# The squares of the keys: from GpSimd to ScalarE

## The edit

The product k*k moves from GpSimd's list to ScalarE's, as an activation with Square, between the silus and the square of the queries. GpSimd keeps only the product q*k, in the own tile. The counts of the two semaphores are adjusted.

```diff
-    sq_act = sig("sq_act", "project", 5, 4)
-    sq_pool = sig("sq_pool", "project", 2, 1)
+    sq_act = sig("sq_act", "project", 6, 5)
+    sq_pool = sig("sq_pool", "project", 1, 0)
...
-        return {"kk": (sq_pool, 1), "qk": (sq_pool, 2), "qq": (sq_act, 1)}[name]
+        return {"kk": (sq_act, 1), "qk": (sq_pool, 1), "qq": (sq_act, 2)}[name]
...
             def squares(j):
-                if not runs("project", j):
+                if not runs("project", j) or not own("project", j):
                     return
                 i = tile("project", j)
                 need(pool, sums, sums.upto(j - 1))
-                k, q = M["k"][:, i % 4, :], M["q"][:, i % 2, :]
-                need(pool, silu, silu.at(j, nth(SILU, j, XK)))
-                pool.tensor_tensor(M["sq"]["kk"][:, :], k, k, ALU.mult).then_inc(Sm["sq_pool"], 1)
-                if own("project", j):
-                    need(pool, silu, silu.at(j, nth(SILU, j, XQ)))
-                    pool.tensor_tensor(M["sq"]["qk"][:, :], q, k, ALU.mult).then_inc(Sm["sq_pool"], 1)
+                need(pool, silu, silu.at(j, max(nth(SILU, j, XK), nth(SILU, j, XQ))))
+                pool.tensor_tensor(M["sq"]["qk"][:, :], M["q"][:, i % 2, :], M["k"][:, i % 4, :], ALU.mult).then_inc(Sm["sq_pool"], 1)
...
+            def square_k(j):
+                if not runs("project", j):
+                    return
+                need(act, sums, sums.upto(j - 1))
+                need(act, silu, silu.at(j, nth(SILU, j, XK)))
+                act.activation(M["sq"]["kk"][:, :], M["k"][:, tile("project", j) % 4, :], ACT.Square).then_inc(Sm["sq_act"], 1)
...
                 silu_of(j, XK)
                 silu_of(j, XQ)
+                square_k(j)
                 square_q(j)
                 take_k(j)
                 take_n(j, 2)
```

## The program it belongs to

```python
q = silu(conv(x @ Wq.T))            # causal convolution over 4 tokens, per channel
k = silu(conv(x @ Wk.T))
v = silu(conv(x @ Wv.T))
v_hat = k @ Wsv.T                   # per head
e = v_hat - v
s = stack(sqrt(sum(e*e)), sum(abs(e)), 1 - cosine(v_hat, v))
beta = sigmoid(mlp_b(s))
amp = mlp_a(s)
r = k / max(norm(k), 1e-12)         # needs sum(k*k)
g = -exp(A_log) * softplus(r * amp + dt_bias)
qn = q * rsqrt(sum(q*q) + 1e-6) * 128 ** -0.5
kn = k * rsqrt(sum(k*k) + 1e-6)     # needs sum(k*k)
for t in tokens:
    S = S * exp(g[t])
    S = S + kn[t] (v[t] - kn[t] @ S) * beta[t]
    o[t] = qn[t] @ S
out = x + (normed(o) * sigmoid(gate)) @ Wo.T
```

## Baseline

| | us |
|---|---|
| time, median of 3 runs (lowest to highest) | 2490.63 (2475.41 to 2519.95) |
| time of the profiled execution | 2468.43 |
| its span, slowest core (all: 2440.0 to 2466.7) | 2466.7 |
| busy TensorE | 2049.7 (83%) |
| busy VectorE | 1769.5 (72%) |
| busy ScalarE | 1473.9 (60%) |
| busy GpSimd | 1026.8 (42%) |

### Its profile

The page is one execution under the profiler, slowest core; times in us unless marked ns, Lnnn a source line. Parts: engine busy times, 40 slices in busy tenths (PEclk is TensorE's granted clock), DMA queues, the critical chain, the costliest instruction groups (busy, mean ns, idle before and its releaser), DMA issues. The chain is left out here.

```text
span 2466.7 us, 97675 instructions; the slowest of 8 cores (2440.0 to 2466.7 us)
## 1 busy us (share of the span) xinstructions
PE 2049.7 (83%) x39440; PEld 1314.3 (53%) x39440; DVE 1769.5 (72%) x4996; ACT 1473.9 (60%) x4872; POOL 1026.8 (42%) x1671
## 2 busy tenths in 40 slices
PE   3958898888788888988788888889788888888688
PEld 2424565555555565555456555556455555555443
DVE  4846778777777778787677777787678877777323
ACT  1355666666656676666567566766567675767211
POOL 1034444544345454445444454445444444444200
PEclk8987898989879898999889898989789898989589
DMA  4000000000000000000000000000000000000101
GB/s 133 1 14 15 3 17 3 16 3 3 17 2 17 2 17 3 17 3 3 18 3 17 3 17 3 17 3 3 17 3 17 3 17 3 17 3 3 72 2 39
DMA packets 16302, 34.82 MB, mean 14 GB/s; under 512 B 2528, under 2 KB 5472, under 8 KB 15456
## 3 DMA queue, kind: packets, MB, share of 16 engines
q1 hardware_dynamic: 15552, 27.10, 3.4%
q10 hardware_dynamic: 288, 1.31, 0.1%
HBM read 26.05 MB, written 2.36 MB: 12 GB/s over the span
## 5 line engine op out<-in xcount | busy, mean ns | idle before, releaser
L1559 DVE TENSOR_TENSOR h_keys<-h_keys,h_decay_up 128x512 f32<-128x512 f32 x384 | 310.0, 807 | 66.2 <-PE h_ps_prods L875 64.0
L792 PE MATMUL h_ps_kv<-yT,wqkv 128*128 128x512 f32 x520 | 321.9, 706 | 11.0 <-PEq L84 5.5
L875 PE MATMUL h_ps_prods<-h_keys 128*32 128x16 f32 (+1 forms) x11776 | 253.7, 200 | 86.8 <-DVE h_keys L1562 49.2
L779 PE MATMUL h_ps_kv<-yT,wqkv 128*128 128x512 f32 x512 | 310.0, 740 | 8.1 <-ACT h_keys L1109 5.1
L875 PEld LDWEIGHTS h_ps_prods<-h_keys 128*32 128x32 f32 x11776 | 200.7, 120 | 204.8 <-issue 108.3
L702 POOL TENSOR_TENSOR h_del<-h_u,h_del 128x512 f32<-128x512 f32 x64 | 105.6, 1650 | 465.0 <-DVE h_del L1499 465.0
L665 POOL TENSOR_TENSOR h_sq_kk<-h_keys 128x512 f32<-128x512 f32 x64 | 92.6, 1447 | 282.9 <-ACT h_keys L1117 282.9
L1108 ACT COPY h_raw<-h_ps_kv 128x512 f32<-128x512 f32 x128 | 75.2, 587 | 206.3 <-PE h_ps_kv L779 150.8
L1393 DVE SCALAR_TENSOR_TENSOR h_v<-h_raw,h_convw,h_v 128x512 f32<-128x512 f32 x192 | 164.5, 857 | 37.9 <-ACT h_v L1109 34.9
L1393 DVE SCALAR_TENSOR_TENSOR h_keys<-h_raw,h_convw,h_keys 128x512 f32<-128x512 f32 x192 | 161.4, 841 | 20.7 <-ACT h_keys L1109 18.8
L684 POOL TENSOR_TENSOR h_hid<-h_feat,w 128x256 f32<-128x256 f32 x192 | 131.5, 685 | 103.8 <-DVE h_feat L1439 90.6
(11 more groups left out here) (238 smaller groups left out, 5387.5 us busy)
## 6 DMA issues: line engine op xcount, KB each, us to landing
wqkv<-in_wq SPq DMA_DIRECT2D x17, 256.0 KB, 2.7
wqkv<-in_wk SPq DMA_DIRECT2D x17, 256.0 KB, 3.0
wqkv<-in_wv SPq DMA_DIRECT2D x17, 256.0 KB, 4.1
yT<-in_wo SPq DMA_DIRECT2D x1, 4096.0 KB, 14.3
f_x<-in_x SPq DMA_DIRECT2D x3, 1024.0 KB, 8.3
ffn_w<-in_ffn_w SPq DMA_DIRECT2D x1, 1024.0 KB, 5.4
bwT_kept<-bwT SPq DMA_DIRECT2D x1, 1024.0 KB, 4.0
x<-in_x SPq DMA_DIRECT2D x1, 1024.0 KB, 14.8
```

Of the source, the lines that this page charges most:

```text
L779: mm = pe.matmul(out[:, :], M["wqkv"][:, n % 2, x, t * P:(t + 1) * P], M["yT"][:, t, i * TT:(i + 1) * TT], start=(t == 0), stop=(t == sh.k ...
L792: mm = pe.matmul(PS["kv"][:, :], M["wqkv"][:, n % 2, XK, t * P:(t + 1) * P], M["yT"][:, t, i * TT:(i + 1) * TT], start=(t == 0), stop=(t = ...
L875: mm = pe.matmul(out, M["k"][:, i % 4, u * P + rows.start:u * P + rows.stop], right[:, :, u * per + first:u * per + first + n, 1, :], star ...
L1559: dve.tensor_tensor(kk, kk, both_decays(dl, l), ALU.mult).then_inc(Sm["scaled"], 1)
```

## A guess before measuring

Bound by a chain between TensorE, VectorE and ScalarE, no engine full; about 10 us gained in ordinary steps, own steps about even, so 10 to 15 us off 2490.63, put at 2478 us, range 2452 to 2503.

## Timing with the edit

The edit hardly moved the run time (-0.46%).

With the change the kernel takes 2460.33 us, the median of 7 runs (2456.01 to 2467.35); the kernel before, run again beside it, takes 2474.09 us (7 runs). The ratio of the two is 0.9954 with a 95% interval of 0.9933 to 0.9975: 0.46% of 2474 us, or 11.4 us faster, with an interval of 6 to 17 us.

A forecast was written before the change was run, and what follows sets the result against it.

The forecast's parts named there:

- off the path: GpSimd is off the binding chain most of the time, so its 1.60 us in each of 64 steps is not saved by itself.
- a hole of 0.94 us: ScalarE's idle time in an ordinary step, waiting for a transposition of VectorE; the added square of about 0.63 us fits into it.
- That term: VectorE's last tap in ordinary steps: of 0.29 us lost beside GpSimd's square, about 0.2 remains; 48 x 0.2, about 10 us.
- The step that failed: Own steps: ScalarE's square delays up to 0.63 us, 16 times, about 10 us at most; VectorE wins back about that.
- The delay by the square: ScalarE in own steps: a copy began without idle time, so up to 0.63 us is passed on, about 10 us at most.
- The reward on VectorE: Own steps: a tiny operation, median 0.211, took up to 1.23 us beside GpSimd; one product fewer wins back about the delay's cost.
- The sum, 10 to 15 us: Whole kernel: 10 to 15 us off 2490.63, put at 2478 us.
- the 10 us said for the ordinary steps: VectorE's tap freed of GpSimd's product: 48 x 0.2, about 10 us gained.
- The absolute time: Forecast time of the whole kernel with the change: 2478 us, from 2490.63 before.
- The way to the other side: ScalarE's hole is needed elsewhere and the square is passed on in every step: 64 x 0.63 or 40 us, giving 2531 us.

## Afterwards

### Why the prediction was right, and where it was not

The main cause of the measured gain is that, in the ordinary steps, VectorE's last tap of the convolution of the values no longer waits for GpSimd's product k*k. (Three steps of four are ordinary, with keys and values alone; the fourth, the own step, makes queries too, and there GpSimd also makes the product q*k.) With the change kept, and GpSimd multiplying k*k as well into a tile that nothing reads, the ratio to the kernel before was 1.002 (0.998 to 1.0059) and the tap took 1.04 us; with GpSimd filling that tile twice in place of this product, for 1.11 us, the ratio was 0.9959 (0.9942 to 0.9976) and the tap took 0.71 us; the change itself has 0.9954 (0.9933 to 0.9975) and 0.71 us, and with the change in the ordinary steps alone the ratio was 0.9949 (0.9913 to 0.9986). What GpSimd saved did not count as such, since its next instruction waits for VectorE either way.

The steps in order, with means in us of the steps of heads 3 to 15 on all eight cores of each profiled execution. A time "to the silu" runs from the start of ScalarE's scaled copy of the values out of PSUM to the start of their silu, a time "to the logits" from the same start to ScalarE's absolute value of the decay logits, a later point of the step at which ScalarE waits for VectorE:

| kernel | last tap, ordinary | to the silu, ordinary | to the logits, ordinary | last tap, own | to the silu, own | to the logits, own |
|---|---|---|---|---|---|---|
| before | 1.03 | 3.83 | 8.72 | 1.04 | 3.84 | 9.09 |
| the change | 0.71 | 3.70 | 8.66 | 1.27 | 4.05 | 8.89 |
| square on both engines | 1.04 | 3.83 | 8.73 | 1.03 | 3.88 | 9.07 |
| square on neither | 0.71 | 3.71 | 8.64 | 1.27 | 4.06 | 8.98 |
| the change in ordinary steps alone | 0.71 | 3.72 | 8.65 | 1.03 | 3.92 | 9.17 |
| the change in own steps alone | 1.04 | 3.83 | 8.74 | 1.26 | 4.07 | 9.08 |
| a fill for GpSimd's product | 0.71 | 3.70 | 8.62 | 0.72 | 3.82 | 8.90 |

- GpSimd was said to be off the path, and its 1.60 us a step (1.45 in the mean of the 64) not to be saved by themselves. That holds: the wait of its next instruction for VectorE grew from 465.0 to 749.0 us.
- ScalarE's square of 0.63 us was said to fit into a hole of 0.94 us in the ordinary steps. That holds: with the square on ScalarE the silu of the values comes after 3.70 us, with the square on neither engine after 3.71.
- The tap was said to lose 0.29 us, of which 0.2 should arrive. It lost 1.03 - 0.71 = 0.32, and 3.83 - 3.70 = 0.13 arrived at the silu, because ScalarE then comes from its copy of TensorE's `h_xl`, 0.24 us after the tap has ended. That term was sized too large: 48 x 0.13 is 6 us and not 10. At the logits the means differ by 8.72 - 8.66 = 0.06 us only; the three other kernels with the short tap lie at 8.62 to 8.65, the two with the long one at 8.73 and 8.74.
- The step that failed is the one on the own steps. There up to 0.63 us of ScalarE's square was to be passed on, 16 times, and one product in place of two on GpSimd was to win it back. The delay by the square did not come: ScalarE's last copy ahead of the silu, of `h_xl`, begins 3.71 us after the scaled copy, where it began after 3.70, and with the tap kept free by the fill the silu comes after 3.82 us, with the square in ScalarE's list, against 3.84. That no idle time stood ahead of one copy did not mean that the list was full: further on ScalarE had short pauses, and the copies `h_NC`, `h_w` and `h_xl`, begun 0.20 and 0.41 us apart before (1446.92, 1447.12, 1447.53), follow each other at 0.16 us with the change (1448.37, 1448.53, 1448.69).
- The silu of the values does come 0.21 us later in own steps (4.05 against 3.84), but with the square left out of ScalarE altogether it comes just as late, 4.06. What delays it is q*k: with k*k gone from GpSimd's list it begins about 1.05 us earlier after the scaled copy, lies under the last tap and draws that out from 1.04 to 1.27 us.
- The reward on VectorE was there: behind the tap the coefficient operation falls from 1.23 to 0.21 us. That it moves the rest of the step is not shown. With the change an own step is 9.09 - 8.89 = 0.20 us ahead at the logits; but with the fill it is as far ahead, 8.90, although the coefficient operation takes 1.22 us there, and with the change in the own steps alone it is not ahead, 9.08, although the operation takes 0.21. Single cores of the kernel before have means from 8.90 to 9.32. In the time the own steps stay open: with the change in them alone the ratio was 0.997 (0.9935 to 1.0004), which holds a gain as well as none.
- The sum, 10 to 15 us, came out, as 11.4 us (6 to 17) were measured, but in part by luck: the own steps were put at nothing by setting a delay that did not come against a reward that is not seen to arrive. Of the 10 us said for the ordinary steps, some 6 us are seen at the silu and 48 x 0.06, or 3 us, at the logits; by the time with the change in the ordinary steps alone, 0.9949 (0.9913 to 0.9986), their share may also be all of the gain. How the rest of a step passes these tenths on was not settled.
- The absolute time, said to be 2478 us, came out as 2460, since the kernel before itself took 2474 us in the median of seven runs and not the 2490.63 us of the first three; as a ratio, 2478 / 2490.63 is 0.995 and 0.9954 was measured.
- The way to the other side, the square passed on in every step for 40 us more, did not come: with the square left out on both engines the ratio is 0.9931 (0.9898 to 0.9964), which puts its price at about 6 us, by intervals that overlap with those of the change.

### What to carry to other kernels

A product on GpSimd that looks free because GpSimd idles is not free if VectorE works on two SBUF tiles beside it: compare the longest and the median duration of VectorE's instructions of one line, and see what GpSimd ran beside the long ones. An elementwise square has another home on ScalarE, and where its list has a hole behind the place, as the 0.94 us here, or short pauses, as in the own steps, moving it there costs little: about 6 us of 2474 here, a price not told from zero. Taking one such product away lets the next one start earlier, so look where that then lands.

### What the runs showed of the hardware

VectorE and GpSimd took turns here; they did not share. Where the last tap of the values began beside a product of GpSimd that had begun first, it ended 0.55 us after that product. There are 482 such taps on the eight cores of the kernel before, nine in ten of them between 0.546 and 0.549 us, whether the tap began 1.11 us behind the product's start (most steps) or 0.53 (the first step of a head). Beside GpSimd's product k*k, which reads SBUF, operations of VectorE that read PSUM kept their times (0.34 us for `h_rhs` and 0.31 us for the transposition from PSUM, in both kernels), while the tap, which reads two SBUF tiles, was drawn out from 0.71 to 1.04 us. Beside the product q*k an operation on four columns was drawn out from 0.21 to 1.23 us. It goes both ways: GpSimd's product took 1.04 us at its shortest and 1.60 us behind a tap that had begun first. The wait stands in the profile as duration, not as idle time, so no view of waits names it.

The Trainium skill, "SBUF — State Buffer", section "Who interferes with whom", states this rule: "A DVE instruction with two SBUF inputs contends with a GpSimd instruction that reads SBUF" (DVE is VectorE), not with one that only writes it, and the order of issue decides which of the two is blocked. This case's traces agree, on the reading side with the numbers above, on the writing side with the fills: in the first step of a head, 104 times on the eight cores for heads 3 to 15, a fill of 0.52 us ran under the last tap, and the tap took 0.71 us in the mean where it took 1.05 beside the product. The same section says that ScalarE waits for no one. In the kernel with the change ScalarE's square took 0.63 us in the median whether it ran beside these taps (400 of its 512 executions) or not, and the first two taps took 1.54 us with it beside them (the square from 1413.79 to 1414.42), as in the kernel before without it.
